# Eight-core transformer layer: centred rows straight from PE, scales taken out of the chain, first tiles one by one, last hidden tile in two parts

### What does this kernel compute?

```python
def _layernorm(x, axis=-1, eps=1e-05):
    m = jnp.mean(x, axis=axis, keepdims=True)
    v = jnp.var(x, axis=axis, keepdims=True)
    return (x - m) / jnp.sqrt(v + eps)
...
        score = jnp.einsum('bhnd,bhmd->bhnm', q, k) * scale
        causal = jnp.tril(jnp.ones((S, S), dtype=bool))
        score = jnp.where(causal, score, -jnp.inf)
        attn = jax.nn.softmax(score, axis=-1)
        out = jnp.einsum('bhnm,bhmd->bhnd', attn, v)
...
            scale = jnp.max(jnp.abs(xb), axis=-1, keepdims=True) / 6.0
            scale = jnp.maximum(scale, jnp.float32(1e-12))
            xn = xb / scale
            idx = jnp.searchsorted(_MID, jnp.abs(xn))
            q = _GRID[idx] * jnp.sign(xn) * scale
...
        gate = fp4_linear(x, w_gate)
        y = fp4_linear(x, w_up)
        h = jax.nn.silu(gate) * y
        return fp4_linear(h, w_down)
    x = L0_attn_x
    x = x + _L0_attn_ref(_layernorm(x, axis=-1), L0_attn_Wq, L0_attn_Wk, L0_attn_Wv, L0_attn_Wo)
    x = x + _L0_ffn_ref(_layernorm(x, axis=-1), L0_ffn_w_gate, L0_ffn_w_up, L0_ffn_w_down)
    return x
```

### Which lines change?

- Head: layernorm statistics, turning and the first projections run in groups of tiles (0), (1), (2, 3) instead of two halves; K of the first tiles is projected and drained per tile. Two of the dummy matmuls wait for steps of the layernorm.
- Rows: PE computes the centred rows directly (OP now uses centred x and output weights with their row mean taken away, XC and WC on GpSimd), in blocks of 16 with a guard value in a 17th place, so that the reciprocal can be taken of the maximum itself. A second pair of matmuls (OY) still gives the rows themselves for the variance and the residual. NM is gone.
- Scales (`x_scale`, `h_scale`, `w_scale`) go to GpSimd, those of x and h outside the chain; they are needed at the last step alone.
- The down-projection's weights (w, 2) are quantised by DVE instead of GpSimd.
- The last tile's h: its first 256 columns are finished, turned and multiplied (DM) ahead of the last 96 (h_finished, HU, DN).
- All engines' lists of steps are arranged anew. For tile 2, XT, G, U and HG come behind the last PV instead of ahead of it.

The diff, cut to its core (of ORDER the first and last lines for PE and DVE and the first for GpSimd):

```diff
+
+GROUPS = ((0,), (1,), (2, 3))
...
-WARM = (S, P)
+WARM = (S, P, S, S)
+
+ROOM = BLK + 1
+GUARD = 6.0 * TINY
 NUDGE = -(1.0 - 2.0 ** -22)
+SIXTH = 6.0 * DOWN * (1.0 - 2.0 ** -22)
...
+
+LAST = TILES[-1]
+AHEAD = 2 * P
...
-        "D.0.14:7 C.0.1:01 XNT.0:2 C.0.0:34 PQ.0:2 PK:5 XNT.1:6 PQ.1:7 PD.1:6 S.0.0 S.0.1 PD.0:2 C.1.0:65 TP:7 VP:1 "
-        "C.1.1:20 S.1.0 S.1.1 T.0.0:4 C.1.3:73 C.1.2:21 S.1.3 S.1.2 E.0.1:54 E.0.0:06 T.1.0:4 W.0:3 C.2.1:51 C.2.0:02 "
...
-        "PV.3.0.3:2 PV.3.0.2:2 PV.3.1.3:2 PV.3.1.0:2 PV.3.1.2:2 E.3.6:41 E.3.7:36 U.1:5 XT.2:1 PV.3.2.1:2 PV.3.2.2:2 "
-        "G.2:1 U.2:4 PV.3.3.0:2 PV.3.1.1:2 PV.3.2.3:2 PV.3.3.2:2 PV.3.3.1:2 PV.3.3.3:2 PV.3.2.0:2 D.1.3:6 OT.3:2 "
-        "D.1.5:6 ONT.3:2 OP.3:2 HT.0:4 D.1.4:6 DN.0:4 D.1.20:6 XT.3:0 G.3:0 U.3:4 HT.2:2 D.1.2:6 DN.2:2 D.1.1:6 HT.1:2 "
-        "DN.1:2 HT.3:4 DN.3:4",
...
+        "D.0.8:2 C.0.1:01 D.2.1:2 D.3.1:2 XNT.0:2 PQ.0:2 PK.0:3 XNT.1:4 C.0.0:56 XNT.2:3 S.0.1 S.0.0 PD.1:3 C.1.0:42 "
+        "PD.0:5 PQ.1:7 PK.1:1 TP:0 C.1.1:15 S.1.1 S.1.0 T.0.0:6 VP:3 C.1.2:51 E.0.0:06 T.1.0:7 S.1.2 E.0.1:42 C.1.3:76 "
+        "S.1.3 E.1.0:10 E.1.1:24 C.2.2:05 C.2.3:13 S.2.2 S.2.3 T.1.1:7 C.2.0:26 S.2.0 C.2.7:54 S.2.7 E.1.2:37 E.1.3:61 "
...
+        "PV.3.0.0:5 PV.3.1.0:5 PV.3.0.2:5 PV.3.1.1:5 G.1:1 OP.2:7 E.3.7:03 E.3.6:24 U.1:6 PV.3.1.3:5 PV.3.2.2:5 "
+        "PV.3.2.3:5 PV.3.0.1:5 PV.3.2.1:5 PV.3.1.2:5 PV.3.2.0:5 PV.3.0.3:5 PV.3.3.0:5 PV.3.3.2:5 PV.3.3.1:5 PV.3.3.3:5 "
+        "D.1.6:7 OT.3:5 XT.2:2 W.2:6 ONT.3:5 D.1.4:7 OP.3:5 OY.3:2 G.2:6 U.2:4 D.1.22:7 XT.3:6 D.1.3:7 G.3:6 U.3:4 "
+        "HT.0:2 D.1.7:7 DN.0:2 HT.1:4 D.1.5:7 DN.1:4 D.1.8:7 HT.2:4 D.1.2:7 HT.3:2 DN.2:4 HU.3:2 DM.3:6 DN.3:6",
...
-        "h_scale.1 HG.2 HM.2 h_absmax.2 h_scale.2 h_inverse.2 h_inverse.1 NO.3 h_quotient.2 AD.3 NM.3 x_absmax.3 "
-        "x_scale.3 x_inverse.3 x_quotient.3 x_binade.3 x_rounded.3 x_rest.3 x_quantised.3 h_binade.2 h_rounded.2 "
-        "h_rest.2 h_quantised.2 HG.3 HM.3 h_absmax.3 h_scale.3 h_inverse.3 h_quotient.3 h_binade.3 h_rounded.3 "
-        "h_rest.3 h_quantised.3",
...
+        "ST.0 OWN ST.1 XN.0 ST.2 XN.1 XN.2 w_absmax.1 w_absmax.0 w_absmax.2 w_inverse.1 M.0.0 M.0.3 M.0.2 RE.0 M.0.1 "
+        "w_inverse.0 RE.1 M.1.2 M.1.3 M.1.1 M.1.0 w_inverse.2 LO.1 LO.0 M.1.5 w_quotient.2 M.1.4 WM M.1.7 M.1.6 M.2.5 "
...
+        "h_inverse.0 x_inverse.2 x_quotient.2 HG.1 HM.1 h_absmax.1 x_rounded.2 h_inverse.1 x_rest.2 x_quantised.2 NO.3 "
+        "x_absmax.3 AD.3 x_inverse.3 x_quotient.3 HG.2 x_rounded.3 x_rest.3 x_quantised.3 HM.2 h_absmax.2 h_inverse.2 "
+        "h_quotient.2 HG.3 HM.3 h_absmax.3 h_inverse.3 h_quotient.3 h_rounded.2 h_rest.2 h_rounded.3 h_quantised.2 "
+        "h_rest.3 h_quantised.3 h_finished.3",
...
+        "LN.0 PAD LN.1 LN.2 KF.0 w_scale.1 KF.1 ONES.0 w_nudged.1 XC.2 w_quotient.1 w_scale.0 KS.0 ONES.1 KS.1 "
+        "w_nudged.0 KS.2 KS.3 w_scale.2 w_rounded.1 XC.1 K.0.1 w_quotient.0 K.0.2 K.0.3 K.0.0 XC.0 K.1.0 K.1.1 "
...
+OFF_CHAIN = ("x_nudged", "x_scale", "h_scale")
...
-        def quantise(eng, what, nudged, apart, curved, n, src, am, sc, iv, v, c, dst):
+        def quantise(eng, what, nudged, apart, curved, guard, n, src, am, sc, iv, v, c, dst):
             add, c = (BASE, c.bitcast(BF16)[:, 0:n]) if curved else (ROUNDER, c)
             if what == "absmax":
-                return eng.tensor_reduce(am, blocks(src), AX, ALU.max, apply_absolute_value=True)
+                return eng.tensor_reduce(am, src if guard else blocks(src), AX, ALU.max, apply_absolute_value=True)
             if what == "scale":
                 return eng.tensor_scalar(sc, am, -UP / 6.0, -TINY * UP, ALU.mult, ALU.min)
             if what == "inverse":
-                return eng.reciprocal(iv, sc)
+                return eng.reciprocal(iv, am if guard else sc)
             if what == "nudged":
-                return eng.tensor_scalar(iv, iv, NUDGE, None, ALU.mult)
+                return eng.tensor_scalar(iv, iv, SIXTH if guard else NUDGE, None, ALU.mult)
             if what == "quotient" and nudged:
-                return eng.tensor_tensor(blocks(v), blocks(src), spread(iv, n), ALU.mult)
+                return eng.tensor_tensor(blocks(v), src[:, :, 0:BLK] if guard else blocks(src), spread(iv, n), ALU.mult)
             if what == "quotient":
...
+        def centred(i):
+
+            return bank_of("OP", i)[:, 0:D // BLK * ROOM].rearrange("p (k e) -> p k e", e=ROOM)
+
         def x_args(i):
-            return D, yn[:, i, :], xm[:, i, :], xsc[:, i, :], xiv[:, i, :], xv[:, i, :], xc[:, i, :], xq[:, i, :]
+            return D, centred(i), xm[:, i, :], xsc[:, i, :], xiv[:, i, :], xv[:, i, :], xc[:, i, :], xq[:, i, :]
 
         def h_args(i):
-            return F, hh[:, i, :], hm[:, i, :], hsc[:, i, :], hiv[:, i, :], hv[:, i, :], hc[:, i, :], hq[:, i, 0:F]
+            return F, hh[:, i, :, :], hm[:, i, :], hsc[:, i, :], hiv[:, i, :], hv[:, i, :], hc[:, i, :], hq[:, i, 0:F]
...
+                elif name == "WC":
+                    if new(wo_known, 2):
+                        pool.wait_ge(wo_known, 2)
+                    nc.gpsimd.tensor_scalar(woc[:, :, 0:BLK], blocks(wa[:, 3, :]), womean[:, 0:1], None, ALU.subtract).then_inc(wo_centred, 1)
+                elif name == "XC":
+                    i, = at
+                    f = next(k for k, g in enumerate(GROUPS) if i in g)
+                    if new(ln_moments, f + 1):
+                        pool.wait_ge(ln_moments, f + 1)
+                    nc.gpsimd.tensor_scalar(xcent[:, i, :, 0:BLK], blocks(xs[:, i, :]), mv[:, i, 0:1], None, ALU.subtract).then_inc(x_centred[i], 1)
...
                 elif name == "AD":
                     i, = at
-                    if new(chain[i], done("o_projected", i)):
-                        dve.wait_ge(chain[i], done("o_projected", i))
-                    nc.vector.bn_stats(ystats[:, i, :], bank_of("OP", i)[:, 0:D]).then_inc(chain[i], 1)
-                    if new(chain[i], done("y_stats", i)):
-                        dve.wait_ge(chain[i], done("y_stats", i))
-                    nc.vector.bn_aggr(ymv[:, i, :], ystats[:, i, :]).then_inc(chain[i], 1)
-                elif name == "NM":
-
-
-                    i, = at
-                    if new(chain[i], done("y_moments", i)):
-                        dve.wait_ge(chain[i], done("y_moments", i))
-                    nc.vector.tensor_scalar(yn[:, i, :], bank_of("OP", i)[:, 0:D], ymv[:, i, 0:1], None, ALU.subtract).then_inc(chain[i], 1)
+                    if new(y_projected[i], 1):
+                        dve.wait_ge(y_projected[i], 1)
+                    nc.vector.bn_stats(ystats[:, i, :], bank_of("OY", i)[:, 0:D]).then_inc(y_known[i], 1)
+                    if new(y_known[i], 1):
+                        dve.wait_ge(y_known[i], 1)
+                    nc.vector.bn_aggr(ymv[:, i, :], ystats[:, i, :]).then_inc(y_known[i], 1)
+                elif name == "WM":
+                    if new(wa_loaded, 16):
+                        dve.wait_ge(wa_loaded, 16)
+                    nc.vector.bn_stats(wostats[:, :], wa[:, 3, :]).then_inc(wo_known, 1)
+                    if new(wo_known, 1):
+                        dve.wait_ge(wo_known, 1)
+                    nc.vector.bn_aggr(womean[:, :], wostats[:, :]).then_inc(wo_known, 1)
+                elif name == "h_finished":
+                    i, = at
+                    if new(chain[i], done("h_rest", i)):
+                        dve.wait_ge(chain[i], done("h_rest", i))
+                    if new(h_scaled[i], 1):
+                        dve.wait_ge(h_scaled[i], 1)
+                    nc.vector.tensor_tensor(blocks(hq[:, i, AHEAD:F]), blocks(hv[:, i, AHEAD:F]), spread(hsc[:, i, AHEAD // BLK:], F - AHEAD), ALU.mult)\
+                        .then_inc(rest_quantised, 1)
...
                 elif name == "OP":
+
+
+                    i, = at
+                    claim(pe, new, name, i)
+                    if new(guarded, 3):
+                        pe.wait_ge(guarded, 3)
+                    if new(x_centred[i], 1):
+                        pe.wait_ge(x_centred[i], 1)
+                    nc.tensor.matmul(centred(i), ident[:, :], xcent[:, i, :, :], start=True, stop=False)
+                    if new(wo_centred, 1):
+                        pe.wait_ge(wo_centred, 1)
+                    if new(chain[i], done("on_drained", i)):
+                        pe.wait_ge(chain[i], done("on_drained", i))
+                    nc.tensor.matmul(centred(i), onT[:, i, :], woc[:, :, :], start=False, stop=True).then_inc(chain[i], 1)
+                elif name == "OY":
                     i, = at
                     claim(pe, new, name, i)
                     if new(x_loaded[i // HT_TILES], 16):
                         pe.wait_ge(x_loaded[i // HT_TILES], 16)
-                    nc.tensor.matmul(bank_of("OP", i)[:, 0:D], ident[:, :], xs[:, i, :], start=True, stop=False)
```

(113 more changed lines are left out.)

87 lines of the change are left out of this document (53 added, 34 removed), and 54 rows, old and new, of the table ORDER.

### What does the profiler show before the change?

The page is one execution under the profiler, slowest core; times in us unless marked ns, Lnnn a source line. Parts: engine busy times, 40 slices in busy tenths (PEclk is TensorE's granted clock), DMA queues, the critical chain, the costliest instruction groups (busy, mean ns, idle before and its releaser), DMA issues.

```text
span 75.2 us, 2230 instructions; the slowest of 8 cores (73.7 to 75.2 us)
## 1 busy us (share of the span) xinstructions
PE 66.5 (88%) x860; PEld 45.3 (60%) x860; DVE 60.5 (80%) x156; ACT 47.9 (64%) x120; POOL 44.3 (59%) x96
## 2 busy tenths in 40 slices
PE   3999989999989999999999999999985896766570
PEld 1344538867858658677667776476563794445460
DVE  4863887999999999899999899895998689799000
ACT  3930495977692959889898899898951226522210
POOL 5649189429748497488689588835659630940000
PEclk9999999999999999999999999999999999999855
DMA  0888100734510000000000000000000001001101
GB/s 1 276 115 210 60 0 20 202 98 118 151 56 0 9 4 1 1 9 1 1 10 0 1 1 1 9 1 0 9 0 0 0 0 35 9 1 34 35 0 35
DMA packets 3674, 2.84 MB, mean 38 GB/s; under 512 B 464, under 2 KB 3536, under 8 KB 3664
## 3 DMA queue, kind: packets, MB, share of 16 engines
q1 hardware_dynamic: 3392, 2.57, 13.4%
q10 hardware_dynamic: 272, 0.13, 0.6%
HBM read 1.25 MB, written 0.26 MB: 20 GB/s over the span
## 4 chain that ended last, share of the span: by engine, by line
PE 66%; DVE 16%; SPq 4%; ACT 4%; DMA 3%; issue 3%
PE bank L981 14%; PE bank L831 7%; PE bank L918 6%; PE bank L1021 6%; PE bank L963 5%; PE bank L893 5%; PE bank L950 4%; SPq L493 4%; DVE tokq L779 3%; DMA qstack<-qparts 3%; PE bank L907 2%; PE bank L1004 2%; PE bank L991 2%; PE bank L1042 2%; PE bank L865 1%
## 5 line engine op out<-in xcount | busy, mean ns | idle before, releaser
L661 ACT ACTIVATE pt<-bank 128x512 f32<-128x512 f32 (+1 forms) x44 | 21.6, 557 | 3.7 <-PE bank L950 2.3
L779 DVE TENSOR_REDUCE maxs<-bank 128x1 f32<-128x384 f32 (+1 forms) x32 | 18.4, 614 | 0.7 <-PE bank L918 0.4
L568 POOL TENSOR_SCALAR_AFFINE_SELECT pt<-pt 128x512 f32<-128x512 f32 x16 | 10.0, 637 | 3.3 <-ACT pt L661 3.3
L981 PE MATMUL bank<-pt,vaug 128*32 128x128 f32 x320 | 11.2, 276 | 0.0
L831 PE MATMUL bank<-warm 128*128 128x128 bf16 (+1 forms) x49 | 8.5, 323 | 1.2 <-DVE warm L713 1.2
L981 PEld LDWEIGHTS bank<-pt,vaug 128*32 128x32 f32 x320 | 8.0, 109 | 2.1 <-issue 1.2
L779 DVE TENSOR_REDUCE tokq<-bank 128x2 f32<-128x512 f32 (+1 forms) x12 | 7.5, 681 | 0.6 <-PE bank L907 0.4
L893 PE MATMUL bank<-maskb,identb 128*128 128x128 bf16 (+2 forms) x44 | 7.1, 245 | 0.1
L831 PEld LDWEIGHTS bank<-warm 128*128 128x128 bf16 x49 | 4.2, 110 | 4.7 <-issue 3.2
L950 PE MATMUL bank<-qe,ks 32*128 32x128 f32 x96 | 5.7, 282 | 0.0
L918 PE MATMUL bank<-kstack,qstack 64*128 64x384 bf16 (+1 forms) x32 | 5.3, 356 | 0.3 <-DMA qstack<-qparts 0.3
(11 more groups left out here) (145 smaller groups left out, 149.2 us busy)
## 6 DMA issues: line engine op xcount, KB each, us to landing
kstack<-kparts SPq DMA_DIRECT2D x6, 128.0 KB, 2.4
wraw<-w_ffn SPq DMA_DIRECT2D x3, 192.0 KB, 5.6
qstack<-qparts SPq DMA_DIRECT2D x6, 64.0 KB, 2.3
wa<-w_attn SPq DMA_DIRECT2D x1, 256.0 KB, 3.1
out<-ys SPq DMA_DIRECT2D x4, 64.0 KB, 1.6
xs<-x ACTq DMA_DIRECT2D x1, 128.0 KB, 2.9
xs<-x SPq DMA_DIRECT2D x1, 128.0 KB, 2.7
wstack<-w_stack SPq DMA_DIRECT2D x1, 128.0 KB, 5.2
```

Of the source, the lines that this page charges most:

```text
L568: nc.gpsimd.affine_select(out=w, in_=w, compare_op=ALU.is_ge, fill=0.0, base=0, pattern=[[0, A], [1, P]], channel_multiplier=-1).then_inc( ...
L661: nc.scalar.activation(pt_of(i)[:, ss[0]:ss[-1] + 1, a, 0:w], scores_of("E", i, u)[:, 0:len(ss) * w].rearrange("p (s n) -> p s n", s=len(ss)),
L779: nc.vector.tensor_reduce(maxima(i, a, ss) if i < FIRST else maxs[:, i - FIRST, ss[0], a:a + 1], v, AX, ALU.max, negate=True).then_inc(s_r ...
L981: last = nc.tensor.matmul(pv_bank(i)[VW * a:VW * (a + 1), tile(s // PAIR)], vaug[:, j, A * s + a, :], pt_of(i)[:, s, a, tile(j)], start=(n ...
```

### How fast was the old version?

| what | value |
|---|---|
| time, median of 2 runs | 81.58 us (81.52 to 81.65) |
| profiled execution's own time | 77.05 us |
| span of the profiled execution, slowest of 8 cores | 75.2 us (cores 73.7 to 75.2) |
| PE busy | 66.5 us (88%) |
| DVE busy | 60.5 us (80%) |
| ACT busy | 47.9 us (64%) |
| POOL busy | 44.3 us (59%) |

### What happened to the run time?

New time over old: 0.978, so faster.

| what | before | changed |
|---|---|---|
| time, median | 81.23 us (77.27 to 81.91, 10 runs) | 76.29 us (75.68 to 81.28, 11 runs) |
| ratio to before | | 0.978, 95% interval 0.971 to 0.986 |
| profiled execution's own time | 77.05 us | 75.88 us |
| span of the slowest core (all cores) | 75.2 us (73.7 to 75.2) | 74.2 us (73.5 to 74.2) |
| mean span of the cores with a granted clock of 0.985 or more, over all executions listed by core | 74.7 us (158 cores) | 73.7 us (99 cores) |

The medians differ by more than the ratio because in many executions the granted clock of a core falls for several us in the middle (mean clock under 0.962 on 72 of 288 cores of before and on 4 of 104 of the changed kernel) and that core then ends last; the ratio and the span of the cores at full clock leave these out.

A forecast was written before the change was run, and what follows sets the result against it. Bounds: a layernorm-to-DMA chain in the head, PE busy without a gap in the middle, one dependent chain in the tail. Gains 0.9 + 1.2 - 0.3 + 0.3, about 2.1 us, gave 79.5 us, range 78.0 to 81.5.

The forecast's parts named there:

- The head: Before the stacked scores of tiles 2 and 3: their DMA chain ends earlier, by an estimated 0.8 to 1 us.
- The lead of the first scores: In the head: with tile 0 taken alone, the first scores start 2 to 3 us earlier.
- this order: On DVE in the head: four maxima of tile 1 ahead of the last split make the DMA chain gain less, 0.8 to 1 us.
- Tiles one by one: In the head: taking tile 0 alone lets the first scores start 2 to 3 us earlier.
- Moved work: Tile 1's matmuls (1.65 us) fill time ahead of the DMA, taking about 1.2 us out of the PE-bound stretch.
- Middle: PE-bound stretch: second projection adds 1.3 us, gate and up of tile 2 leave, about 1 us; DVE about even.
- Tail at full clock: Closing chain of the last tile over DVE, ACT and PE: 0.3 us gained in all.
- The centred rows straight from PE: In the tail: centring, 0.36 us, leaves the chain.
- Tile 2's late steps: In the tail: they take back most of the gain; at worst they lengthen it by 2 us.
- The last h in two parts: In the tail: part of the closing down-projection, 1.29 us, is done ahead.

### Why was the prediction right, and which of its steps were not?

The prediction was 79.5 us, about 2.5% faster; measured were 2.2% (interval 1.4 to 2.9%). The mechanism was right in part: PE is the engine that binds from the first scores to the last PV. But the sum came out nearly right by luck. It counted 0.9 us for an earlier start of the stacked scores, which start later; its terms as the profiles measure them at full clock add up to 0.4 us instead of 2.1. The rest of the measured gain, 1.8 us, lies in what the sum left out: the clock of the tail, about 0.4 us, and executions of before in which the stacked scores start later than in the profiled one (the latter is shown in part only, see the open points).

**The main cause.** At full clock the change gains by starting PE's long run earlier. From the dense projection of k (in the changed kernel from the first scores, which now stand ahead of it) to the last PV, PE works with hardly a gap. This run holds the same work in both kernels, 45.7 us before and 45.6 in the changed one, and nearly the same idle time, 0.77 and 0.67 us (means of the eight cores). But it starts at 8.91 us instead of 9.44, and the last PV ends 0.50 us earlier. Two choices of order make this possible, and each was undone alone. With the dense projection (1.1 us) put back ahead of the first scores, PE waited for the turned tiles in front of it, the run started at 9.35 us, and the cores at full clock took 74.9 us, where the changed kernel takes 73.7 and that of before 74.7: the gain was gone. With tile 1's turned scores put back behind the first stacked ones, and as many dummy matmuls in their old place, the stretch from the first stacked score to the last PV took 35.03 us instead of 32.58, 1.82 us of the difference being PE work, and these cores took 76.6 us.

The stretch behind the first stacked score shrank from 33.99 to 32.58 us, but this is not the gain by itself: 0.91 of these 1.41 us went into the later start of the stacked scores, as the work that left the stretch now stands in front of them. PE idled 0.66 us between 18 us and the first stacked score before and 0.40 in the changed kernel, and 0.19 us more behind it.

**The head: wrong sign.** The step that the last DMA lands, and with it the stacked scores start, 0.8 to 1 us earlier failed: in the profiles they start 0.9 us later (22.8 us against 21.9). The lead of the first scores was foreseen, 2 to 3 us; it was 1.66. It does not reach the DMA, because DVE works its list in order and the last split stands behind eight row maxima of tiles 0 and 1 (18.4 us against 17.2 at its end). The prediction named this order and priced it too low. But the DMA is not what sets the start any more: on six of eight cores PE waits for none there. Between the first scores and the stacked ones PE now has 13.3 us of work instead of 10.6, the dense projection and tile 1's turned scores being the difference, and that is more than the 1.66 us of the earlier start. So the prediction counted the earlier start and the moved work as two gains, 0.9 and 1.2 us, though work that moves in front of the stacked scores delays them by all that does not fall into a wait. A variant shows that the split alone would not have helped: with the turned scores moved back and the split ahead of four of these maxima it ended 2.4 us earlier, yet the stacked scores started at 22.7 us all the same, since the delayed maxima kept banks occupied.

**Tiles one by one: no effect.** With tiles 0 and 1 in one group the first scores started at 8.90 us instead of 8.91 and the cores took 73.8 us instead of 73.7. The lead comes from the order of the steps, not from the smaller group.

**Moved work: right in kind, too small.** Tile 1's turned scores were put at 1.2 us; the matmuls alone are 1.65 us, and out of place they cost 2.45 us with the waits that they bring. (The row read for them, at 28.09 us, is of the second half of these scores, which stayed; the half that moved takes the same 1.65 us, at 23.18.)

**Middle: right in kind, 0.3 us too dear.** The second projection of the rows costs twelve matmul passes of 0.11 us for three tiles, 1.3 us as predicted; gate and up of tile 2, which take 1.2 us at their new place, and one turning of 0.1 us leave the stretch (predicted 1 us). The two cancel, where the prediction had 0.3 us lost. With 1.65 us of turned scores moved out this gives 1.65 us less; measured were 1.41, as PE idles 0.23 us in the shorter stretch and 0.04 in the longer one.

**Tail at full clock: small as predicted, but with the other sign.** Predicted was a gain of 0.3 us; from the last PV to the last copy the cores at full clock take 16.57 us instead of 16.43, so 0.14 us are lost. The centred rows straight from PE gain 0.20 us (6.09 instead of 6.29 us from the last PV to the quantised rows). Tile 2's late steps on DVE cost 0.42 us from the last gating to the last step of h (5.53 instead of 5.11), although h_scale, 0.45 us, left that chain: three of tile 2's steps, 1.56 us together, now stand on DVE between tile 3's. The last h in two parts gains 0.04 us, as tile 2's down-projection stands on PE between the turning and the matmuls of tile 3.

**The clock of the tail: missing.** Before, 58 of 216 core executions without a fall in the middle had the mean clock (0.962 to 0.985) of a core that loses the clock at the end. On two cores whose trace shows this fall the granted clock was 0.59 and 0.64 behind 70 us, and from the last step of h to the last copy they took 3.6 us instead of 2.7. The prediction read 1.29 us for the closing down-projection from such a core; the same matmuls take 0.83 us at full clock and 1.49 at the lower one. With eight cores one of them is usually the slowest. In the seven executions of before in which no core's clock fell in the middle the slowest core took 75.7 us on average and the slowest at full clock 75.2; in the nine such executions of the changed kernel 74.5 and 74.3. So of 1.2 us (1.6%, inside the interval) some 0.8 are gained at full clock and 0.4 by the clock of the tail. Dummy matmuls put into the tail of the kernel before kept the clock in all of 28 core executions, with PE busy 3.87 of the 4 us from 66 us on instead of 2.53. In the changed kernel PE is busy 3.36 us there, and at most one of 100 core executions shows the fall. But with 23 dummies taken out of this tail PE was busy 2.6 to 2.9 us, not much more than before, and the clock held on all eight profiled cores and on at least 28 of 29. So that holes in the tail lose the clock is shown for the kernel before; what keeps it in the changed kernel is open.

The Trainium skill, page "TensorE: Matmul & The Clock Gate", Part 1, section "What's actually happening", has the PE's clock set by how busy PE has recently been. The traces of the kernel before agree: 0.64 behind 70 us after a thin stretch, 1.00 with the holes filled; the changed kernel without 23 of its dummies kept 1.00 after a stretch nearly as thin.

**What stays open.** At full clock the eight profiled cores give 0.4 us between the two kernels (0.50 at the last PV, less 0.14 in the tail), the full-clock spans of many executions 1.0 us. Part of this is how early the DMA landed: the first stacked score scatters from 21.3 to 22.5 us over the profiled cores of before, with a median of 21.9, and the kernel before with dummies in its tail alone, whose steps up to there are the same, has 22.35 and ends its last PV at 56.3 us instead of 55.9 (median of its seven cores at full clock). The falls of the clock in the middle are open too. Besides the two variants whose clock fell on nearly every core, it fell to 0.50 on four cores of the variants' traces, each time where PE had just waited 1.8 to 2.6 us for the DMA of the split operands; two other cores waited 1.9 and 2.3 us there and kept it. That the changed kernel has fewer such falls because PE has work in that wait is likely and not shown. The quantisation of the down-projection's weights by DVE, and the scales on GpSimd, were not undone alone.

### What carries over to other kernels?

Where an engine is full over a long run, count the whole run: when it starts, how much work it holds and how long it idles in it. Work moved from behind a wait to ahead of it shortens the stretch behind by its full length, but it delays that stretch by all that the wait does not hold; a start that is won and work that is moved are not two gains. Before pricing an earlier start, follow it through the in-order queues to what it is meant to release; here the first scores came 1.7 us earlier and the stacked ones 0.9 us later. When undoing an order, keep the engine as busy as it was, or the clock answers instead of the order.

### What did the runs show of the hardware that was not expected?

- With two steps moved to another place PE was busy 0.87 of 2 us, with single waits of 0.54 and 0.73 us, and waited 1.35 us soon after; the granted clock fell to 0.50 (1.2 GHz) at 24 us and was still there at 34 us, though PE was busy without a gap from 26 us on (core 3). The time went from about 76 to 85 us.
- In the same variant the DMA of the split operands ended PE's wait for the first stacked score on every core; from the last split on DVE to this score it took 3.8 us on one core and 6.2 us on another of the same execution.
- The six matmul passes of the closing down-projection took 0.83 us on a core at full clock and 1.49 us on one at the lower.
